# A three-layer interaction tower: one more group in split precision, the top network in four steps, another order

**Trace summary.** One profiled execution on the slowest core, in us unless ns is written; L12 is line 12 of the kernel. 1 busy time (PEld: TensorE's weight loads), 2 busy tenths in 40 slices (PEclk: granted clock), 3 DMA queues, 4 the chain that ended last, 5 costly groups with the idle time before them and its releaser, 6 DMA issues.

```text
span 1286.9 us, 12593 instructions
## 1 busy us (share of the span) xinstructions
PE 1214.3 (94%) x4080; PEld 773.3 (60%) x4080; DVE 1104.6 (86%) x740; ACT 735.1 (57%) x863; POOL 896.0 (70%) x452
## 2 busy tenths in 40 slices
PE   0489999999999999999999999999999999999978
PEld 0146666666666666666666666666666666666645
DVE  1279999999999689999999869999999959999870
ACT  1146666656566466656566456665666546666541
POOL 6558778777777568777877658787877748555541
PEclk9899999999999999999999999999999999999987
DMA  6677776677677657767677557767667737763310
GB/s 189 157 181 179 178 166 160 160 173 168 156 161 158 147 124 177 157 159 163 158 170 167 139 117 171 166 153 178 158 159 168 172 78 181 160 168 86 91 37 0
DMA packets 144760, 192.73 MB, mean 150 GB/s; under 512 B 74738, under 2 KB 80182, under 8 KB 136374
## 3 DMA queue, kind: packets, MB, share of 16 engines
q1 hardware_dynamic: 128078, 177.15, 58.2%
q10 hardware_dynamic: 6376, 12.14, 3.5%
q0 software_dynamic: 10240, 2.64, 2.3%
HBM read 179.55 MB, written 12.32 MB: 149 GB/s over the span
## 4 chain that ended last, share of the span: by engine, by line
PE 89%; DMA 4%; DVE 2%; issue 2%; ACT 1%; POOL 1%; SPq 1%; DVEq 0%; ACTq 0%
PE z L357 39%; PE z L369 9%; PE z L371 9%; PE z L381 9%; PE z L401 7%; PE z L390 7%; PE z L392 7%; DMA x_spread<-x_dram 2%; PE z L417 1%; PE z L427 1%; DVE prod L505 1%; PE z L419 1%; DMA x_rot<-x_dram 1%; POOL gathered L312 1%; DMA x_dram<-x 1%
## 5 line engine op out<-in xcount | busy, mean ns | idle before, releaser
L323 POOL TENSOR_TENSOR lo<-prod,hi 128x2048 fp32r<-128x2048 f32 x128 | 589.5, 4606 | 279.5 <-ACT hi L607 278.6
L357 PE MATMUL z<-prod,w_sb 128*128 128x512 f32 (+1 forms) x1216 | 554.9, 599 | 57.7 <-DVE prod L505 57.7
L505 DVE TENSOR_TENSOR prod<-x_slice,x_spread 128x2048 f32<-128x2048 f32 x224 | 511.0, 2281 | 15.2 <-DMA x_spread<-x_dram 12.3
L357 PEld LDWEIGHTS z<-prod,w_sb 128*128 128x128 f32 (+1 forms) x1216 | 233.3, 192 | 293.1 <-issue 279.3
L312 POOL DMA_INDIRECT gathered<-table,idx x320 | 306.3, 957 | 84.4 <-issue 74.3
L607 ACT CAST hi<-prod 128x2048 fp32r<-128x2048 f32 x128 | 243.7, 1904 | 160.7 <-DVE prod L505 158.5
L522 DVE TENSOR_TENSOR half_lo<-half_prod,half_hi 128x1024 fp32r<-128x1024 f32 x192 | 233.9, 1218 | 89.4 <-ACT half_hi L615 89.4
L615 ACT CAST half_hi<-half_prod 128x1024 fp32r<-128x1024 f32 x192 | 194.3, 1012 | 116.2 <-DVE half_prod L514 115.4
L514 DVE TENSOR_TENSOR half_prod<-x_slice,x_spread 128x1024 f32<-128x1024 f32 x192 | 235.1, 1225 | 1.3
L369 PE MATMUL z<-hi,w_lo 128*128 128x512 f32 x512 | 217.4, 425 | 8.0 <-ACT hi L607 8.0
L371 PE MATMUL z<-hi,w_hi 128*128 128x512 f32 x512 | 203.8, 398 | 0.0
(11 more groups left out here) (26 smaller groups left out, 353.2 us busy)
## 6 DMA issues: line engine op xcount, KB each, us to landing
x_spread<-x_dram SPq DMA_DIRECT2D x64, 1024.0 KB, 7.3
x_spread<-x_dram SPq DMA_DIRECT2D x160, 256.0 KB, 7.4
x_rot<-x_dram SPq DMA_DIRECT2D x96, 320.0 KB
x_rot<-x_dram SPq DMA_DIRECT2D x96, 240.0 KB
x_dram<-x ACTq DMA_DIRECT2D x64, 128.0 KB, 4.8
x_left<-x_dram SPq DMA_DIRECT2D x32, 240.0 KB
gathered<-table,idx POOLq DMA_INDIRECT x320, 4.7
x_dram<-gathered SPq DMA_DIRECT2D x32, 80.0 KB, 7.5
```

Of the source, the lines that this page charges most:

```text
L323: nc.gpsimd.tensor_tensor(lo[:, slot], prod[:, PROD_SLOT[at]], hi[:, slot], ALU.subtract).then_inc(lo_made[layer, g], 1)
L357: mm = nc.tensor.matmul(z[layer][:], w, prod[0:rows, slot, k, :], start=(start and k == 0), stop=(stop and c == chunks[-1]))
L505: nc.vector.tensor_tensor(prod[0:ROWS0 if layer == 0 else P, slot, 0:len(chunks), :], left, right, ALU.mult).then_inc(made[layer, g], 1)
```

**Starting point.**

| | before |
|---|---|
| time, median of 3 runs | 1285.81 us (1282.98 to 1288.01) |
| profiled execution's own time | 1288.68 us |
| span in the profile | 1286.9 us |
| TensorE busy (matmul) | 1214.3 us, 94% |
| VectorE busy | 1104.6 us, 86% |
| ScalarE busy | 735.1 us, 57% |
| GpSimd busy | 896.0 us, 70% |
| mean granted TensorE clock | 0.984 of full speed |

**Computes.**

```python
for idx, (W, b) in enumerate(params):
    z = jnp.einsum('bhd,bkd,hks->bsd', x0, xk, W) + b[None, :, None]
    z = jax.nn.relu(z)
    if idx != n_layers - 1:
        half = z.shape[1] // 2
        xk = z[:, :half, :]
        direct.append(z[:, half:, :])
    else:
        direct.append(z)
logit = jnp.sum(jnp.concatenate(direct, axis=1), axis=-1)
...
h = jnp.concatenate([z, dense_ctx], axis=1)
h = jnp.maximum(h @ W_top1 + b_top1, 0.0)
h = jnp.maximum(h @ W_top2 + b_top2, 0.0)
y = h @ W_top3
```

**Change tried.** Group (2, 0), which was whole, becomes split with its low part by GpSimd, so eight of the twelve groups are split and GpSimd makes five low parts per step. In layer 1, group 2 becomes the split one and group 3 the whole one. The four pieces of the dense network (`top1` twice, `top2`, `top3`) are issued in four consecutive steps, one each, instead of all in one step. VectorE forms (1, 0) before (0, 1); TensorE and ScalarE get another order of groups. `base_sb` and `y` now lie in other buffers. GpSimd's fetches stand two by two between low parts.

```diff
-KIND = (("W", "W"), ("P", "V", "W", "P", "V"), ("W", "P", "V", "W", "P"))
+KIND = (("W", "W"), ("P", "V", "P", "W", "V"), ("P", "P", "V", "W", "P"))
...
-KEPT = [(layer, g) for layer, g in GROUP_LIST if KIND[layer][g] != "V"]
+KEPT = [(0, 0), (1, 0), (0, 1), (1, 2), (1, 3), (2, 0), (2, 1), (2, 3), (2, 4)]
...
-PRODUCTS = ((0, 0, 0), (1, 2, 2), (0, 0, 1), (0, 1, 0), (0, 1, 1), (0, 1, 2), (0, 1, 3), (0, 1, 1), (0, 2, 0),
+PRODUCTS = ((0, 0, 0), (1, 2, 2), (0, 1, 0), (0, 0, 1), (0, 1, 1), (0, 1, 2), (0, 1, 3), (0, 1, 1), (0, 2, 0),
...
+def top_piece(s):
+
+    b, piece = divmod(s - 3, TOP_TILES)
+    return (b - 1, piece) if b >= 1 and piece < 4 and s < TILES else (None, None)
...
@@ GpSimd @@
                 lo_part(s, 1, 0)
-                fetch(s + 3, range(0, 3))
-                lo_part(s, 1, 3)
-                fetch(s + 3, range(3, 6))
+                fetch(s + 3, range(0, 2))
+                lo_part(s, 1, 2)
+                fetch(s + 3, range(2, 4))
+                lo_part(s, 2, 0)
+                fetch(s + 3, range(4, 6))
                 lo_part(s, 2, 1)
                 fetch(s + 3, range(6, 8))
                 lo_part(s, 2, 4)
...
@@ TensorE, begin() @@
-                if layer == 0 and (s - 4) % TOP_TILES == 0 and s > TOP_TILES:
-                    pe.wait_ge(y_ready, (s - 4) // TOP_TILES)
+                b, piece = top_piece(s - 1) if layer == 0 else (None, None)
+                if piece == 0:
+                    pe.wait_ge(h1_ready, 4 * b + 2)
+                elif piece == 1:
+                    pe.wait_ge(h1_ready, 4 * (b + 1))
+                elif piece == 2:
+                    pe.wait_ge(h2_ready, 2 * (b + 1))
+                elif piece == 3:
+                    pe.wait_ge(y_ready, b + 1)
...
@@ TensorE, the step @@
-                b = (s - 3) // TOP_TILES - 1 if (s - 3) % TOP_TILES == 0 and TOP_TILES < s < TILES else None
+                b, piece = top_piece(s)
+                high(s - 1, 2, 4)
                 whole(s, 0, 0, start=True)
-                high(s - 1, 2, 4)
                 half_high(s - 1, 2, 2, 1)
+                half_low(s - 1, 2, 2, 1)
+                high(s, 1, 0, start=True)
                 whole(s, 0, 1, stop=True)
-                half_low(s - 1, 2, 2, 1)
                 low(s - 1, 2, 4, stop=True)
-                high(s, 1, 0, start=True)
                 half_high(s, 1, 1, 0)
-                whole(s, 1, 2)
                 half_low(s, 1, 1, 0)
                 low(s, 1, 0)
-                if b is not None:
-                    top1(b, 0)
-                high(s, 1, 3)
+                high(s, 1, 2)
+                whole(s, 1, 3)
                 half_high(s, 1, 1, 1)
-                whole(s, 2, 0, start=True)
+                low(s, 1, 2)
                 half_low(s, 1, 1, 1)
-                if b is not None:
-                    top1(b, 1)
-                low(s, 1, 3)
+                high(s, 2, 0, start=True)
                 half_high(s, 1, 4, 0)
                 half_low(s, 1, 4, 0)
-                if b is not None:
+                if piece == 0:
+                    top1(b, 0)
+                elif piece == 1:
+                    top1(b, 1)
+                elif piece == 2:
                     top2(b)
+                elif piece == 3:
+                    top3(b)
                 high(s, 2, 1)
+                low(s, 2, 0)
                 half_high(s, 1, 4, 1)
                 whole(s, 2, 3)
-                if b is not None:
-                    top3(b)
                 half_low(s, 1, 4, 1, stop=True)
...
@@ VectorE, the step @@
                 product(s, 0, 0)
                 half_product(s - 1, 2, 2, 1)
+                product(s, 1, 0)
+                half_lo_part(s - 1, 2, 2, 1)
                 product(s, 0, 1)
-                half_lo_part(s - 1, 2, 2, 1)
-                product(s, 1, 0)
                 half_product(s, 1, 1, 0)
...
@@ ScalarE, the step @@
-                take_slice(s, 1, 0)
                 half_hi_part(s - 1, 2, 2, 1)
                 take_slice(s, 1, 1)
+                hi_part(s, 1, 0)
                 take_slice(s, 1, 2)
-                hi_part(s, 1, 0)
+                take_slice(s, 1, 3)
                 half_hi_part(s, 1, 1, 0)
-                take_slice(s, 1, 3)
+                hi_part(s, 1, 2)
                 take_slice(s, 2, 0)
                 leave(s - 1, 2)
-                leave(s, 0)
-                hi_part(s, 1, 3)
                 half_hi_part(s, 1, 1, 1)
                 take_slice(s, 1, 4)
+                leave(s, 0)
+                hi_part(s, 2, 0)
                 take_slice(s, 2, 1)
...
                 hi_part(s, 2, 4)
+                take_slice(s + 1, 1, 0)
                 leave(s, 1)
```

More of the change, by code:

```diff
@@ L145, in build @@
         idx = sb("idx", [P, TILES * FETCHES], I32)
-        base_sb = sb("base_sb", [P, TILES * FETCHES], I32)
         gathered = sb("gathered", [P, FETCH_SLOTS, FETCHES, DIM])
@@ L169, in build @@
         direct2 = sb("direct2", [P, 2, COLS])
+        base_sb = direct2[:, 0, 0:TILES * FETCHES].bitcast(I32)
         pooled = sb("pooled", [P, 2, 2, TOP_N])
@@ L172, in build @@
         h2 = h1[:, 0:TOP2 // P, :]
-        y = sb("y", [1, TOP_N])
+        y = h1[0:1, TOP1 // P - 1, :]
         z = [pb(f"z{layer}", [SIZE, COLS]) for layer in range(3)]
@@ L277, in _ @@
             sp.dma_start(idx[:], ids).then_inc(ids_landed, 16)
-            sp.dma_start(base_sb[:], bases).then_inc(ids_landed, 16)
+            sp.dma_start(base_sb, bases).then_inc(ids_landed, 16)
             sp.dma_start(w0_sb[:], w0a).then_inc(w0_landed, 16)
@@ L410, in top1 @@
                     pe.wait_ge(dense_landed[b % 2], 16 * (b // 2 + 1))
-                    pe.wait_ge(left_z[0], min(TOP_TILES * (b + 1) + 4, TILES))
                 else:
                     pe.wait_ge(h1_ready, 4 * b + 2)
+                pe.wait_ge(left_z[0], min(TOP_TILES * (b + 1) + 4 + half, TILES))
                 for k in range(2):
@@ L424, in top2 @@
                 pe.wait_ge(h1_ready, 4 * (b + 1))
+                pe.wait_ge(left_z[0], min(TOP_TILES * (b + 1) + 6, TILES))
                 for m in range(TOP2 // P):
@@ L432, in top3 @@
                 pe.wait_ge(h2_ready, 2 * (b + 1))
+                pe.wait_ge(left_z[0], min(TOP_TILES * (b + 1) + 7, TILES))
                 for k in range(TOP2 // P):
@@ L545, in _ @@
             dve.wait_ge(ids_landed, 32)
-            nc.vector.tensor_tensor(idx[:], idx[:], base_sb[:], ALU.add).then_inc(ids_ready, 1)
+            nc.vector.tensor_tensor(idx[:], idx[:], base_sb, ALU.add).then_inc(ids_ready, 1)
             dve.wait_ge(w0_landed, 32)
@@ L651, in relu_top1 @@
             def relu_top1(b, half):
+                if b > 0 and half == 1:
+                    act.wait_ge(out_written, 16 * b)
                 relu_top(top_ps, h1[:, 2 * half:2 * half + 2, :], h1_done, 2 * b + half + 1, h1_ready, 3 + 2 * half)
@@ L658, in give_y @@
                 act.wait_ge(y_done, b + 1)
-                if b > 0:
-                    act.wait_ge(out_written, 16 * b)
-                nc.scalar.copy(y[:], top_ps[0:1, 0, :]).then_inc(y_ready, 1)
+                nc.scalar.copy(y, top_ps[0:1, 0, :]).then_inc(y_ready, 1)
                 act.wait_ge(y_ready, b + 1)
-                act.dma_start(out[b * TOP_N:(b + 1) * TOP_N].rearrange("b o -> o b"), y[:]).then_inc(out_written, 16)
+                act.dma_start(out[b * TOP_N:(b + 1) * TOP_N].rearrange("b o -> o b"), y).then_inc(out_written, 16)
             act.wait_ge(ids_landed, 32)
@@ L680, in _ @@
             for s in range(TILES + 3):
-                b = (s - 3) // TOP_TILES - 1 if (s - 3) % TOP_TILES == 0 and TOP_TILES < s < TILES else None
-                take_slice(s, 1, 0)
+                b, piece = top_piece(s)
                 half_hi_part(s - 1, 2, 2, 1)
                 take_slice(s, 1, 1)
+                hi_part(s, 1, 0)
                 take_slice(s, 1, 2)
-                hi_part(s, 1, 0)
+                take_slice(s, 1, 3)
                 half_hi_part(s, 1, 1, 0)
-                take_slice(s, 1, 3)
+                hi_part(s, 1, 2)
                 take_slice(s, 2, 0)
                 leave(s - 1, 2)
-                leave(s, 0)
-                hi_part(s, 1, 3)
                 half_hi_part(s, 1, 1, 1)
                 take_slice(s, 1, 4)
+                leave(s, 0)
+                hi_part(s, 2, 0)
                 take_slice(s, 2, 1)
-                if b is not None:
-                    relu_top1(b, 0)
+                half_hi_part(s, 1, 4, 0)
                 take_slice(s, 2, 3)
-                half_hi_part(s, 1, 4, 0)
-                if b is not None:
-                    relu_top1(b, 1)
                 hi_part(s, 2, 1)
@@ L704, in _ @@
                 half_hi_part(s, 1, 4, 1)
-                if b is not None:
+                if piece == 0:
+                    relu_top1(b, 0)
+                elif piece == 1:
+                    relu_top1(b, 1)
+                elif piece == 2:
```

(5 more changed lines are left out.)

**Effect.** Change in run time: -1.3%.

The changed kernel takes 1267.33 us (median of 4 runs, 1267.1 to 1271.87), the kernel before 1285.9 us (median of 4). The ratio is 0.9866, 95% interval 0.9836 to 0.9895: 18.6 us or 1.3% faster. The profiled execution of the changed kernel took 1271.87 us; the other three took 1267.1 to 1267.4 us.

What follows compares the result with a forecast made beforehand. TensorE was taken to bound the kernel wherever all three layers run. 1285.8 us, less 19.5 for the split, less 3 for spreading the top pieces, plus 3 for waits, gave about 1266 us, range 1257 to 1281 us.

Steps and rivals of the forecast that it cites:

- The main cause: TensorE, layer 2: group (2, 0) from whole to split removes 0.65 us per step, 19 to 20 us over roughly 30 steps.
- the new order as a risk: Low parts wait for casts behind ScalarE's reordered queue: step 36.3 us, about 1297 us; slower by over 0.5% had chance 0.07.
- GpSimd's load: GpSimd per step: five low parts, ten fetches and idle before each make 35.2 us, against TensorE's 35.28 us.
- the friction: TensorE, GpSimd and VectorE end within a microsecond of each other, so waits between them show: 3 us of gain taken back.
- The top pieces: Dense network's four pieces cost 11.3 us, matmuls some 9.5 us; spreading gives up to 1.8 us three times, counted 3 us.
- The two wrong terms: The 3 us gained by spreading the dense network's pieces and the 3 us taken back for waits between three engines.

**Why the prediction was right.**

Forecast were 1266 us and a step of 35.28 us; measured were 1267.3 us and 35.29 us.

**The main cause, right in place, a little large in size.** TensorE sets the step, and one group of layer 2 turned from eight float32 matmuls, 3.43 us, into twelve float32r ones, 2.79 us. The step went from 35.93 to 35.29 us, and 28 steps of it are 18 us of the 18.6 us gained. The forecast had 19.5 us, from roughly 30 steps of 0.65 us. With this group whole again and everything else of the change kept, the kernel took 1283.7 us against 1285.2 us of the kernel before, ratio 0.9991 (0.9972 to 1.0009), and its step was 35.91 us. So without the split nothing of the gain in the steps is left. By the Trainium skill, page "FP8 and Floating Point Precision", section "TensorE Precision Notes", true FP32 makes four passes through the array, high and low parts each by each; the split makes three of them. The trace agrees only roughly: 0.86 us for a whole chunk and 0.70 us for a split one, where three quarters would be 0.645 us by estimate.

**Not seen: the split needs the order.** The forecast named the new order as a risk and gave it no share in the gain. But with the split alone, in the old order and with the pieces of the dense network in one step, the kernel took 1280.1 us, a ratio of 0.9968, only 5.1 us less than before. In that order ScalarE had one cast, three activations and one half cast in a row, 4.9 us, while GpSimd waited for the cast and VectorE for the half cast. GpSimd, with some 34.95 us of work per step, lost 0.6 us in each step to the cast, which made the step 35.55 us. With the cast alone moved to the front the wait went over to VectorE, 1.74 us per step: step 35.96 us, 1291.7 us. With only the two activations of layer 0 moved behind both casts, as in the changed kernel, the step was 35.29 us and the time 1275.7 us. That is 4.4 us of the 12.8 us that the split alone lacks; the rest is not in the plain steps.

**GpSimd's load, right, and what was said of the friction, wrong.** The forecast put GpSimd at 35.2 us per step and took back 3 us because three engines that end within a microsecond would show each other's waits. GpSimd's load is 35.0 to 35.1 us. The waits cost the plain steps nothing: their length is TensorE's own work to 0.01 us. That step of the forecast failed; here close loads were harmless once no program order tied them into a loop. That GpSimd is next in line was shown by leaving four of TensorE's matmuls per step out: of 0.93 us only 0.26 us came in plain steps, and the kernel took 1246.8 us.

The low part takes 4.63 us and VectorE's product of the same size 2.28 us. The Trainium skill, "GPSIMD Engine Reference", section 3.1, gives 4497 and 2293 ns for an add of that length on the two engines; the trace's subtraction and product agree within 3%.

**The top pieces, wrong.** The forecast took 3 us for spreading the four pieces over four steps, because it put their matmuls at 9.5 us of the 11.3 us that they cost. The failed term is that estimate: 9.5 us is 44 matmuls at `top2`'s 0.216 us, while each half of `top1` takes 3.36 us for its twelve, 0.28 us each. The pieces are 11.3 us of TensorE work in either place, before and after. The spread avoids a loss with eight groups split, though: with the pieces in one step again, in the new order, a block cost 12.3 us, 3 us more for three blocks. Per block 0.8 us of it is TensorE waiting for casts, or what is made from them, that ScalarE held behind `top1`'s activations. The time was 1269.6 us, 2.3 us more, within the scatter of the runs.

The two wrong terms, 3 us each, had opposite signs, so the sum owes part of its accuracy to chance. The remaining ledger, start 3.5 us longer and end 2.3 us shorter, was not in the forecast. It is no larger than what executions of the changed kernel differ by among themselves, 4.8 us. Such differences go with the granted TensorE clock: of 19 executions of the kernel before, the four with a mean of 0.987 or more took 1279.5 to 1281.7 us, the others 1282.7 to 1287.8 us.

**What stays open.** The kernel in old order with the activations moved is still 8.4 us behind the changed one. The traces put 4.0 us of it into the steps with pieces of the dense network; as the pieces in one step cost 3 us more than spread in the new order too, most of that is likely their place. Another 4.0 us lie in the two steps after layer 0's last tile, 61.7 us instead of 57.7 us, where the old order has TensorE wait 1.9 us for a cast of ScalarE. The order alone, without the split, shortens these steps by 4.0 us as well. Which of its moves does it was not tried.

**What to carry to other kernels.**

When one engine bounds a periodic loop, what moves the time is its work per period, and here the period could be read from the trace to 0.01 us. But count the next engine as well, and then look for stretches of an idle-looking engine's program where it serves two full engines one after the other: ScalarE was busy 62% of the time in the kernel with the split alone, and still one misplaced pair of activations took a quarter of a microsecond of each plain step, 0.26 us of the 0.64 us that the split is worth there. A wait removed at one place may stand at the next; compare the length of every loop, not of the one that the profile shows.

**What the runs showed that I had not expected.**

The same fix, a cast moved ahead of the work in front of it, made the kernel 11.6 us slower (1291.7 against 1280.1 us) because it held up the smaller cast behind, and VectorE with it. An engine that is behind by load catches up in steps where the bound engine has extra work: with four matmuls left out, the steps after a block of top pieces ran at 34.34 us, below GpSimd's own 35.0 us, until its lead was used up. And a matmul of 256 columns cost TensorE 0.28 us on average in `top1`, against 0.216 us in `top2`: by their starts those with 16 rows of weights took 0.31 us, those with 128 rows 0.24 to 0.27 us.
